# A Mamba-style kernel with a graph layer: 20 of the 128 turned sums of a chunk by ACT's scaled copy and POOL's addition, and the constants in a row ahead of the rows

## The chip, the cores and the metric

The kernel runs on one core of one Trainium2 chip. The metric is the device time of one execution in microseconds (us). Engines: PE is TensorE (matmuls and transposes, into PSUM banks of 128x512 f32), DVE is VectorE, ACT is ScalarE, POOL is GpSimd, and SP is SyncE, which here only issues DMAs. Each runs its own list of instructions in order and waits on semaphores.

## What is computed

All in float32. `x` is 4096x256, `adj` 4096x4096, and T is the length 4096.

```python
a = adj + eye(4096); d = sum(a, axis=1) ** -0.5
x = x + relu(((d[:, None] * a * d[None, :]) @ layernorm(x)) @ W.T + b)
h = layernorm(x) @ W_fc1.T + b_fc1                     # 512 wide
u, z = split(h @ W_in.T, 2)                            # 1024 channels each
u = silu(causal_conv4(u) + conv_b)
dt, B, C = split(u @ W_xproj.T, [32, 48])              # B, C: 16 states
delta = softplus(dt @ W_dt.T + b_dt)
state = exp(delta * A) * state + delta * u * B         # per token, channel, state
y = sum over the 16 states of state * C + u * D
out = x + ((y * silu(z)) @ W_out.T) @ W_fc2.T + b_fc2
```

## The kernel before, in words

**Set-up.** The first part reads all of `adj` once, row tile by row tile (32 tiles of 128 rows, 2 MB each, two buffers), and DVE sums each row (line 1228) for `d`. Beside it PE multiplies the normalized rows of `x` with the graph layer's weights (scaled rows go to `xw_scratch` in HBM), folds weights together, and makes the graph layer's products of the first two chunks. Ahead of that stand PE's 128 small products of `winT` with `b_fc1` (line 908). SP loads `b_fc1` and `winT` (4 MB, semaphore `first_landed`), then the rows; ACT's queue issues the other constants (lines 570 and 573, `const_landed`). PE's first products wait for `first_landed`, the next (line 959) for all constants. DVE makes the taps' weights `taps_w` with 36 small instructions after its last row tile.

**Chunks.** Then come 8 chunks k of 512 tokens. A chunk has 128 units, x = (g * 16 + s) * 4 + q: 2 groups g of 4 channel blocks q, and 16 states s. Of each unit:
- ACT makes the decay, exp(delta * A), into one of two PSUM banks (line 741).
- POOL makes the drive, delta * u * B, into one of four buffers (line 517), so it can be at most four units ahead of the scan: `drive_of` waits for `scanned`.
- DVE runs the scan over 512 tokens (line 1312) into a ring of ten tiles `hbuf`.
- After the four scans of a state, PE turns them (transposes, line 1071), by blocks b of 128 tokens, into one of two banks `bank_t` (b even: 0, odd: 1). This turned state is item n = (g * 16 + s) * 4 + b.
- DVE multiplies the turned state with the column of C and adds it to `yT` (`add_up`, line 1322), five units later: after scan x it does sum n = x - 5. That frees the bank (`t_free`), which PE waits for before it turns item n + 2.

Everything else of a chunk is written out by hand: tables at the top give for each piece the unit x beside which each engine issues it. On PE stand beside the turns: the graph layer's 64 products for chunk k+2 (`GNN_AT`, the last of each half is followed by `own_product`, which reads the own rows `xwi`, at x = 54 and 115), the products for u and z, the convolution by taps, dt, the turns of y and the output products. POOL has the silu products (line 507) at SILU_AT + 4, the pairs of delta and du (lines 500 and 502) at `DU_AT`, and `start_out` (line 494) at x = 44, four additions of `x1` and a bias into `xo`. With the tables' values the silu products stand at 35, 39, 43, 49, 53, 59, 63, 67, 75, 82, 89, 96, 101, 108, 110 and 112, and the pairs at 17, 20, 24, 28, 114, 117, 120 and 123. DVE has four gates per group and, at x = 63 to 65 and 122 to 124, the three parts of `x1` (the graph layer's output with the residual, and its variance). Chunks 0 to 5 do the graph layer's work for chunk k+2; chunk 6 prepares only chunk 7; chunk 7 prepares nothing.

SP's queue goes through the same units: the rows of B, the tiles of `adj` and of `xw` (six buffers), the taps (at x = 21, 32, 42, 52, ...), and at `OWN_AT` = 12 `load_own`: `xin` from `x` and `xwi` from `xw_scratch`, 512 KB each. ACT's loop has a constant lag of 8 (`ACT_LAG`): at its unit x it takes what PE did at x - 8.

```python
                nc.vector.scalar_tensor_tensor(yT[:, g, b, :], bank_t[b % T_BANKS][:], ccol[:, bass.ds((k % 2) * TB + b, 1), s],
                                               yT[:, g, b, :], ALU.mult, ALU.add).then_inc(t_free, 1)
```

In the trace `x` stands for the tile `x1` and `fc_b` for `fc2_b`; `big` holds u, du, z, eight of the ring's tiles, delta and the drives.

## Time and profile before

| | |
|---|---|
| runs | 2333.09, 2339.89, 2340.11 us, median 2339.89 |
| the profiled execution | 2339.03 us, its span 2337.2 us |
| PE clock granted, mean | 0.907 of full speed |
| busy of the span | PE 82%, DVE 93%, ACT 57%, POOL 72% |
| first scan starts at | 344.9 us |
| last scan starts at | 2307.4 us |

Busy shares are means over the set-up and the chunks, which have different limits. A row of the trace gives the engine, the line of the kernel and the operation, the tiles written and read, and what ended the idle time before it. That an engine is idle matters only where it is the one the others wait for. The start of an instruction can lie before the end of the one before it on the same engine, so the step from start to start, and not the duration, says what an instruction costs in a dense stretch.

### The profile page before, as it was taken

Reading aid. Unit: us, or ns where it says so; the run is one execution under the profiler, and the core shown is the slowest. Engines: PE = TensorE matmul, PEld = TensorE weight load, DVE = VectorE, ACT = ScalarE, POOL = GpSimd, SP = SyncE. Lnnn points to the kernel's source line nnn. Section 1 sums busy time; section 2 is a strip of 40 time slices with the busy share of each in tenths; the row PEclk is TensorE's granted clock in tenths of the full one; section 3 lists DMA queues with packets and bytes.
Section 4 is the critical chain, followed back from the end, with each engine's and each line's share of the span. In section 5 each row is a group of like instructions: output and inputs, shape, how many; then the busy total and the mean of one; then the engine's idle time right before and its main releaser. Section 6 shows DMA issues by size and latency. Waiting matters only on the chain. (4 is left out here: it accounts for less than half of the span.)

```text
span 2337.2 us, 31683 instructions
## 1 busy us (share of the span) xinstructions
PE 1919.3 (82%) x9352; PEld 1320.9 (57%) x9352; DVE 2166.1 (93%) x2488; ACT 1331.3 (57%) x2548; POOL 1676.6 (72%) x1419
## 2 busy tenths in 40 slices
PE   5998887988798879887989798878989676867576
PEld 5776734665565556555655565656655443435454
DVE  4577639999999999999999999999999999999996
ACT  0111166657675757565755676566657575756452
POOL 1111139879887889788987988798878897888772
PEclk9999998999799979997999899998999798977676
DMA  8899615772467337733675357624772144211110
GB/s 323 349 414 403 252 37 149 209 193 78 133 194 205 100 104 193 194 107 102 181 200 148 90 153 216 173 78 145 212 200 76 44 105 122 59 35 43 36 36 10
DMA packets 229706, 356.61 MB, mean 153 GB/s; under 512 B 27024, under 2 KB 147472, under 8 KB 224944
## 3 DMA queue, kind: packets, MB, share of 16 engines
q1 hardware_dynamic: 212544, 334.06, 46.9%
q10 hardware_dynamic: 17008, 20.71, 2.7%
q8 instruction: 70, 1.15, 0.2%
q14 instruction: 84, 0.69, 0.1%
HBM read 331.33 MB, written 23.34 MB: 152 GB/s over the span
## 5 line engine op out<-in xcount | busy, mean ns | idle before, releaser
L517 POOL TENSOR_TENSOR big<-big,bcast 128x512 f32<-128x512 f32 x1024 | 1295.3, 1277 | 328.4 <-DVE big L1312 292.5
L1312 DVE TENSOR_TENSOR_SCAN big<-decay,state,big 128x512 f32<-128x512 f32 x922 | 1175.4, 1275 | 27.7 <-POOL big L517 27.5
L741 ACT ACTIVATE decay<-big,amat 128x512 f32<-128x512 f32 x1024 | 707.6, 691 | 708.2 <-DVE big L1312 628.1
L1071 PE MATMUL bank_t<-ident,big 128*128 128x128 f32 x3688 | 698.4, 307 | 265.3 <-DVE yT L1322 249.6
L1071 PEld LDWEIGHTS bank_t<-ident,big 128*128 128x128 f32 x3688 | 476.8, 155 | 599.9 <-DVE yT L1322 385.3
L1322 DVE SCALAR_TENSOR_TENSOR yT<-bank_t,ccol,yT 128x512 f32<-128x512 f32 x1024 | 744.6, 727 | 4.7 <-PE bank_t L1071 4.5
L978 PE MATMUL bank_g<-big,adj_all 128*128 128x256 f32 x1536 | 390.7, 386 | 0.3 <-DMA big<-xw_scratch 0.2
L978 PEld LDWEIGHTS bank_g<-big,adj_all 128*128 128x128 f32 x1536 | 280.2, 195 | 64.4 <-issue 37.8
L1005 PE MATMUL bank_a<-xlnT,win_c 128*128 128x512 f32 x512 | 277.9, 630 | 5.6 <-ACT big L665 4.9
L507 POOL TENSOR_TENSOR big<-big,th 128x512 f32<-128x512 f32 x128 | 163.2, 1276 | 31.0 <-ACT th L669 28.5
L473 POOL TENSOR_TENSOR ud<-ud,mhalf 128x1 f32<-128x1 f32 x32 | 17.6, 549 | 229.2 <-DVE ud L1236 229.2
L1071 PE MATMUL bank_t<-ident,adj_all 128*128 128x128 f32 x408 | 127.5, 313 | 57.5 <-DVE yT L1322 57.2
L1228 DVE TENSOR_REDUCE ud<-big 128x1 f32<-128x4096 f32 x32 | 141.3, 4416 | 33.4 <-DMA big<-in_adj 33.4
L1093 PE MATMUL bank_d<-wout_c,big 128*128 128x256 f32 x512 | 137.3, 394 | 0.0
L1071 PEld LDWEIGHTS bank_t<-ident,adj_all 128*128 128x128 f32 x408 | 61.4, 150 | 128.7 <-DVE yT L1322 92.0
L1312 DVE TENSOR_TENSOR_SCAN adj_all<-decay,state,big 128x512 f32<-128x512 f32 x102 | 130.0, 1275 | 0.0
L1093 PEld LDWEIGHTS bank_d<-wout_c,big 128*128 128x128 f32 x512 | 97.4, 200 | 12.1
L1005 PEld LDWEIGHTS bank_a<-xlnT,win_c 128*128 128x128 f32 x512 | 84.9, 203 | 16.5 <-ACT big L665 8.0
L1062 PE MATMUL bank_a<-dbc,wdt 128*128 128x512 f32 x128 | 71.8, 647 | 22.4 <-ACT big L665 12.7
L500 POOL TENSOR_TENSOR big<-big 128x512 f32<-128x512 f32 x64 | 81.5, 1274 | 5.7 <-ACT big L706 5.7
L502 POOL TENSOR_TENSOR big<-big 128x512 f32<-128x512 f32 x64 | 81.3, 1271 | 5.0
L669 ACT ACTIVATE th<-th 128x512 f32<-128x512 f32 x124 | 76.7, 618 | 0.0
(121 smaller groups left out, 1809.3 us busy)
## 6 DMA issues: line engine op xcount, KB each, us to landing
big<-in_adj SPq DMA_DIRECT2D x32, 2048.0 KB, 9.4
bcast<-b_scratch SPq DMA_DIRECT2D x256, 256.0 KB, 3.6
taps<-pre_scratch SPq DMA_DIRECT2D x224, 256.0 KB, 5.1
adj_all<-in_adjT SPq DMA_DIRECT2D x384, 128.0 KB, 3.4
big<-xw_scratch SPq DMA_DIRECT2D x384, 128.0 KB, 4.1
pre_scratch<-upre ACTq DMA_DIRECT2D x56, 256.0 KB, 5.6
adj_all<-in_adjT SPq DMA_DIRECT2D x32, 256.0 KB, 8.3
taps<-in_adjT SPq DMA_DIRECT2D x32, 256.0 KB, 9.3
```

The lines of the kernel that those rows point to most:

```text
L500: nc.gpsimd.tensor_tensor(delta[:, i, :], delta[:, i, :], du[:, i, :], ALU.add).then_inc(delta_ready, 1)
L502: nc.gpsimd.tensor_tensor(du[:, i, :], delta[:, i, :], u[:, i, :], ALU.mult).then_inc(du_ready, 1)
L507: nc.gpsimd.tensor_tensor(dst, dst, th[:, use % 2, :], ALU.mult).then_inc(silu_done, 1)
L517: nc.gpsimd.tensor_tensor(drive[:, unit % DRV_SLOTS, :], du[:, g * G + q, :], bcast[:, s % B_SLOTS, :], ALU.mult).then_inc(drive_ready, 1)
L741: nc.scalar.activation(decay[unit % DEC_SLOTS][:], delta[:, g * G + q, :], ACT.Exp, scale=amat[:, g * G + q, s:s + 1]).then_inc(decay_read ...
L978: mm = nc.tensor.matmul(bank_g[:, b * C:(b + 1) * C], adj_r[:, s, b * P:(b + 1) * P], xw_r[:, s, :], start=(j == 0 and b == 0), stop=False ...
L1005: mm = nc.tensor.matmul(dst[:], win_c[:, f, c * P:(c + 1) * P], xlnT[:, bass.ds((k % 2) * FT + f, 1), :].rearrange("p o t -> p (o t)"), st ...
L1071: mm = nc.tensor.transpose(bank_t[b % T_BANKS][:, q * P:(q + 1) * P], hbuf[(k * UNITS + n - b + q) % H_SLOTS][:, b * P:(b + 1) * P], ident[:])
L1093: mm = nc.tensor.matmul(dst[:, (b % 2) * C:(b % 2 + 1) * C], zs[:, q, b * P:(b + 1) * P], wout_c[:, g * G + q, :], start=False, stop=(q == ...
L1228: nc.vector.reduce_sum(stat[:, b, 0:1], rows[:, b % 2, :], AX_X).then_inc(rows_free, 1)
L1312: nc.vector.tensor_tensor_scan(hbuf[tile % H_SLOTS], decay[unit % DEC_SLOTS][:], drive[:, unit % DRV_SLOTS, :], state[:, s, g * G + q:g * ...
L1322: nc.vector.scalar_tensor_tensor(yT[:, g, b, :], bank_t[b % T_BANKS][:], ccol[:, bass.ds((k % 2) * TB + b, 1), s], yT[:, g, b, :], ALU.mul ...
```

## The change

- 20 of the 128 turned sums of a chunk leave DVE: the items n with b = 3 of the states s = 6 to 15, in both groups (`by_pool`). ACT copies the turned bank, scaled by the column of C, into one of two new tiles `part_sum` (`copy_of`, beside its unit x = n + 7, before all else of that unit); POOL adds the tile to `yT` (`add_copy`, beside its unit x = n + 11, after all else). DVE does nothing at its step x = n + 5, so at x = 32, 36, ... 68 and 96, 100, ... 124, and at 0 and 4 of the next chunk. POOL's additions stand at x = 38, 42, ... 74 and 102, 106, ... 126, and 2, 6 and 10 of the next chunk.
- PE waits for `copied` where the bank's item went this way, and for `summed` before it turns y of block 3.
- For the room of `part_sum`, `x1` is now the same tile as `xwi`. So the own rows can only be loaded once POOL has read x1 in `start_out`: `OWN_AT` goes from 12 to 52, with a wait for `xo_ready`. The set-up's scaled rows go through the second half of `xo`.
- All constants but `wout` and `wfc2T` are issued by SP in a row ahead of the rows of `adj`, `winT` first. PE's first products wait for all of them. DVE's 36 small instructions stand before the row tiles.

```diff
+BY_POOL = 6
+COPIES = 2
+COPY_LAG = 7
+SUM_LAG = 11
+def by_pool(n):
+    return n % TB == TB - 1 and n // TB % NS >= BY_POOL
+POOL_PER = sum(by_pool(n) for n in range(UNITS))
+DVE_PER = UNITS - POOL_PER
+assert POOL_PER % COPIES == 0
+def order_of(n):
+    return sum(by_pool(m) == by_pool(n) for m in range(n + 1))
...
-OWN_AT = 12
+OWN_AT = 52
...
+        part_sum = sb("part_sum", COPIES, T)
...
+        x1 = xwi
+        xj, xws, xnT = xin, xo[:, 1], xwi
...
-        FIRST = [
+        CONSTS = [
+            (winT, t["winT"].rearrange("(m p) e -> p m e", p=P)),
+            (wfc1, t["wfc1"].rearrange("(m p) f -> p m f", p=P)),
             (bfc1, t["bfc1"]),
-            (winT, t["winT"].rearrange("(m p) e -> p m e", p=P)),
-        ]
-        CONSTS = [
-            (wfc1, t["wfc1"].rearrange("(m p) f -> p m f", p=P)),
             (gnn_w, t["gnn_w"].rearrange("(f p) o -> p f o", p=P)),
...
+            for dst, src in CONSTS:
+                sp.dma_start(dst, src).then_inc(const_landed, 16)
+            sp.wait_ge(pool_const, 4)
+            for dst, src in PADDED:
+                sp.dma_start(dst, src).then_inc(const_landed, 16)
             with sp.Fori(0, NJ // SETUP_SLOTS) as jp:
                 for b in range(SETUP_SLOTS):
                     j = jp * SETUP_SLOTS + b
...
                         if x == OWN_AT:
                             sp.wait_ge(a_full, a_use(k, "xln", FT - 1))
+                            sp.wait_ge(xo_ready, (k + 2) * TB)
                             load_own(k + 2)
...
             sp.wait_ge(a_full, first_use("xln", FT - 1))
+            sp.wait_ge(xo_ready, TB)
             load_own(1)
...
+            def add_copy(k, n):
+                g, s, b, i = n // (NS * TB), n // TB % NS, n % TB, k * POOL_PER + order_of(n)
+                if s == BY_POOL:
+                    pool.wait_ge(t_free, k * DVE_PER + order_of(n - TB))
+                pool.wait_ge(copied, i)
+                pool.wait_ge(summed, i - 1 + COPIES)
+                nc.gpsimd.tensor_tensor(yT[:, g, b, :], yT[:, g, b, :], part_sum[:, order_of(n) % COPIES, :],
+                                        ALU.add).then_inc(summed, 1)
...
+                            n = x - SUM_LAG
+                            if n >= 0 and by_pool(n):
+                                add_copy(k, n)
+                            elif n < 0 and not first and by_pool(n + UNITS):
+                                add_copy(k - 1, n + UNITS)
...
-            for dst, src in CONSTS:
-                act.dma_start(dst, src).then_inc(const_landed, 16)
-            act.wait_ge(pool_const, 4)
-            for dst, src in PADDED:
-                act.dma_start(dst, src).then_inc(const_landed, 16)
             act.wait_ge(const_landed, CONST_ALL)
...
+            def copy_of(k, n):
+                s, b, i = n // TB % NS, n % TB, k * POOL_PER + order_of(n)
+                act.wait_ge(t_full, k * UNITS + n + 1 + TB)
+                act.wait_ge(summed, i)
+                nc.scalar.activation(part_sum[:, order_of(n) % COPIES, :], bank_t[b % T_BANKS][:], ACT.Copy,
+                                     scale=ccol[:, bass.ds((k % 2) * TB + b, 1), s]).then_inc(copied, 1)
...
+                n = x - COPY_LAG
+                if n >= 0 and by_pool(n):
+                    copy_of(k, n)
+                elif n < 0 and not first and by_pool(n + UNITS):
+                    copy_of(k - 1, n + UNITS)
...
-            pe.wait_ge(first_landed, 16 * len(FIRST))
+            pe.wait_ge(const_landed, CONST_ALL)
+            pe.wait_ge(pool_const, 6)
...
@@ -908,9 +963,6 @@
                     mm = nc.tensor.matmul(dst[:, c:c + 1], winT[:, m, c * P:(c + 1) * P], bfc1[:, m:m + 1],
                                           start=(m == 0), stop=(m == KT - 1))
             mm.then_inc(a_full, 1)
-            pe.wait_ge(const_landed, CONST_ALL)
-            pe.wait_ge(pool_const, 6)
...
+            def wait_left(k, n):
+                k, n = (k, n) if n >= 0 else (k - 1, n + UNITS)
+                if by_pool(n):
+                    pe.wait_ge(copied, k * POOL_PER + order_of(n))
+                else:
+                    pe.wait_ge(t_free, k * DVE_PER + order_of(n))
             def turn_h(k, g, s, b, first):
                 n = (g * NS + s) * TB + b
                 if b == 0:
                     pe.wait_ge(scanned, k * UNITS + (g * NS + s + 1) * G + SCAN_FREE)
                 if n >= T_BANKS or not first:
-                    pe.wait_ge(t_free, k * UNITS + n - T_BANKS + 1)
+                    wait_left(k, n - T_BANKS)
...
-                pe.wait_ge(t_free, k * UNITS + ((g + 1) * NS - 1) * TB + b + 1)
+                n = ((g + 1) * NS - 1) * TB + b
+                if by_pool(n):
+                    pe.wait_ge(summed, k * POOL_PER + order_of(n) + COPIES)
+                else:
+                    pe.wait_ge(t_free, k * DVE_PER + order_of(n))
...
+            dve.wait_ge(act_const, 1)
+            nc.vector.tensor_scalar(amat[:], amat[:], -1.0, None, ALU.mult).then_inc(dve_const, 1)
+            dve.wait_ge(const_landed, CONST_ALL)
+            dve.wait_ge(pool_const, 6)
+            nc.vector.tensor_tensor(fold, ident[:, 0:CG], ident[:, CG:2 * CG], ALU.add).then_inc(dve_const, 1)
...
             me.per = 2 * SETUP_SLOTS
             with dve.Fori(0, NJ // SETUP_SLOTS) as jp:
...
-            dve.wait_ge(act_const, 1)
-            nc.vector.tensor_scalar(amat[:], amat[:], -1.0, None, ALU.mult).then_inc(dve_const, 1)
-            dve.wait_ge(const_landed, CONST_ALL)
...
             def add_up(k, n, started):
                 g, s, b = n // (NS * TB), n // TB % NS, n % TB
+                if by_pool(n):
+                    return
                 dve.wait_ge(t_full, k * UNITS + n + 1 + TB)
                 if s == 0:
                     dve.wait_ge(a_free, started + A_BANKS)
                 else:
-                    dve.wait_ge(t_free, k * UNITS + n - TB + 1)
+                    dve.wait_ge(t_free, k * DVE_PER + order_of(n - TB))
                 nc.vector.scalar_tensor_tensor(yT[:, g, b, :], bank_t[b % T_BANKS][:], ccol[:, bass.ds((k % 2) * TB + b, 1), s],
                                                yT[:, g, b, :], ALU.mult, ALU.add).then_inc(t_free, 1)
```

DVE, chunk 0, from the scan x = 31 on. First before, then with the change. `bank_t0` and `bank_t1` are the two banks, `big2` holds the drives, `saved` and `t_full` guard the ring of ten tiles.

```order
L1312 SCALAR_TENSOR_TENSOR big<-decay1,state,big2 128x512 [waits drive_ready,decay_ready]
L1322 SCALAR_TENSOR_TENSOR yT<-bank_t0,ccol,yT 128x512 [waits t_free,t_full]
L1312 SCALAR_TENSOR_TENSOR big<-decay0,state,big2 128x512 [waits drive_ready,decay_ready]
L1322 SCALAR_TENSOR_TENSOR yT<-bank_t1,ccol,yT 128x512 [waits t_free,t_full]
L1312 SCALAR_TENSOR_TENSOR big<-decay1,state,big2 128x512 [waits drive_ready,decay_ready]
L1322 SCALAR_TENSOR_TENSOR yT<-bank_t0,ccol,yT 128x512 [waits t_free,t_full]
L1312 SCALAR_TENSOR_TENSOR big<-decay0,state,big2 128x512 [waits decay_ready,drive_ready,saved,t_full]
L1322 SCALAR_TENSOR_TENSOR yT<-bank_t1,ccol,yT 128x512 [waits t_free,t_full]
L1312 SCALAR_TENSOR_TENSOR big<-decay1,state,big2 128x512 [waits drive_ready,decay_ready]
L1322 SCALAR_TENSOR_TENSOR yT<-bank_t0,ccol,yT 128x512 [waits t_free,t_full]
```

```order
L1377 SCALAR_TENSOR_TENSOR big<-decay1,state,big2 128x512 [waits drive_ready,decay_ready]
L1389 SCALAR_TENSOR_TENSOR yT<-bank_t0,ccol,yT 128x512 [waits t_free,t_full]
L1377 SCALAR_TENSOR_TENSOR big<-decay0,state,big2 128x512 [waits drive_ready,decay_ready]
L1377 SCALAR_TENSOR_TENSOR big<-decay1,state,big2 128x512 [waits drive_ready,decay_ready]
L1389 SCALAR_TENSOR_TENSOR yT<-bank_t0,ccol,yT 128x512 [waits t_free,t_full]
L1377 SCALAR_TENSOR_TENSOR big<-decay0,state,big2 128x512 [waits decay_ready,drive_ready,saved,t_full]
L1389 SCALAR_TENSOR_TENSOR yT<-bank_t1,ccol,yT 128x512 [waits t_free,t_full]
L1377 SCALAR_TENSOR_TENSOR big<-decay1,state,big2 128x512 [waits drive_ready,decay_ready]
L1389 SCALAR_TENSOR_TENSOR yT<-bank_t0,ccol,yT 128x512 [waits t_free,t_full]
L1377 SCALAR_TENSOR_TENSOR big<-decay0,state,big2 128x512 [waits drive_ready,decay_ready]
```

One sum, that of item 27 in bank_t1 at x = 32, is gone between two scans; the same happens at every fourth step after it.

ACT with the change, from unit 33 on: decays, the copy, then what stood there before.

```order
L779 ACTIVATE decay1<-big2,amat 128x512 [waits scanned]
L779 ACTIVATE decay0<-big2,amat 128x512 [waits scanned]
L787 ACTIVATE part_sum<-bank_t1,ccol 128x512 [waits summed,t_full]
L689 ACTIVATE upre<-bank_a1,bin_c 128x512 [waits pre_stored,a_full]
L691 DMA pre_scratch<-upre 128x512 [waits a_free]
L779 ACTIVATE decay1<-big2,amat 128x512 [waits scanned]
L701 ACTIVATE th<-bank_a0,convb 128x512 [waits silu_done,a_full,du_ready]
L703 ACTIVATE big<-bank_a0,convb 128x512
```

The copy stands behind the decay of unit 34 and ahead of the activation of a product and its store; before, that activation followed the decay at once.

POOL with the change, from unit 36 on: drives (L542), silu products (L532), start_out (L519) and the new additions (L552).

```order
L542 TENSOR_TENSOR big2<-big,bcast 128x512 [waits scanned,b_landed1]
L542 TENSOR_TENSOR big2<-big,bcast 128x512 [waits scanned] x2
L552 TENSOR_TENSOR yT<-yT,part_sum 128x512 [waits summed,copied,t_free]
L542 TENSOR_TENSOR big2<-big,bcast 128x512 [waits scanned]
L532 TENSOR_TENSOR big<-big,th 128x512 [waits tanh_ready]
L542 TENSOR_TENSOR big2<-big,bcast 128x512 [waits scanned,b_landed2]
L542 TENSOR_TENSOR big2<-big,bcast 128x512 [waits scanned] x2
L552 TENSOR_TENSOR yT<-yT,part_sum 128x512 [waits summed,copied]
L542 TENSOR_TENSOR big2<-big,bcast 128x512 [waits scanned]
L532 TENSOR_TENSOR big<-big,th 128x512 [waits tanh_ready]
```

The additions come behind the drives of units 38 and 42, so three or four of POOL's other instructions lie between two of them.

SP's queue at the units 48 to 53, before and then with the change: rows of B, taps, and the tiles of the graph layer.

```order
L393 DMA big2<-xw_scratch 128x256
L413 DMA taps<-pre_scratch 32x4x512 [waits a_full,pre_stored]
L413 DMA taps<-pre_scratch 32x4x512 x3
L391 DMA adj_all<-in_adjT 128x256 [waits adj_free]
L393 DMA big2<-xw_scratch 128x256
L398 DMA bcast<-b_scratch 128x512 [waits drive_ready]
L391 DMA adj_all<-in_adjT 128x256 [waits adj_free]
```

```order
L420 DMA bcast<-b_scratch 128x512 [waits drive_ready]
L435 DMA taps<-pre_scratch 32x4x512 [waits a_full,pre_stored]
L435 DMA taps<-pre_scratch 32x4x512 x3
L406 DMA xin<-in_x 128x4x256 [waits xo_ready,a_full]
L407 DMA xwi<-xw_scratch 128x4x256
L413 DMA adj_all<-in_adjT 128x256 [waits adj_free]
L415 DMA big2<-xw_scratch 128x256
```

The own rows, 1 MB, now stand behind the taps and ahead of the tiles of `adj` and `xw` that the products of unit 54 and later read.

## Rows read from the trace of the kernel before

**Rows 1.** Windows of the middle: us, busy of each engine (count), PE clock, DMA share, GB/s.
```profile
1300.00:1550.00 250.00, 216.98 (x1116) 148.72 (x1115) 249.60 (x285) 163.84 (x313) 208.58 (x171) 0.95 0.55 153
```

**Rows 2.** The page's groups by line: busy us, mean ns, idle before and its releaser.
```profile
L517 POOL TENSOR_TENSOR big<-big,bcast 128x512 f32<-128x512 f32 x1024 | 1295.3, 1277 | 328.4 <-DVE big L1312 292.5
L1312 DVE TENSOR_TENSOR_SCAN big<-decay,state,big 128x512 f32<-128x512 f32 x922 | 1175.4, 1275 | 27.7 <-POOL big L517 27.5
L741 ACT ACTIVATE decay<-big,amat 128x512 f32<-128x512 f32 x1024 | 707.6, 691 | 708.2 <-DVE big L1312 628.1
...
L1322 DVE SCALAR_TENSOR_TENSOR yT<-bank_t,ccol,yT 128x512 f32<-128x512 f32 x1024 | 744.6, 727 | 4.7 <-PE bank_t L1071 4.5
...
L1228 DVE TENSOR_REDUCE ud<-big 128x1 f32<-128x4096 f32 x32 | 141.3, 4416 | 33.4 <-DMA big<-in_adj 33.4
```

**Rows 3.** Timeline of DVE: start us, us, line, operation, out<-in, count.
```profile
1504.24 1.28 DVE L1312 TENSOR_TENSOR_SCAN big<-decay,state,big 128x512 f32<-128x512 f32 x1
...
1507.27 0.73 DVE L1322 SCALAR_TENSOR_TENSOR yT<-bank_t,ccol,yT 128x512 f32<-128x512 f32 x1
1507.91 1.28 DVE L1312 TENSOR_TENSOR_SCAN big<-decay,state,big 128x512 f32<-128x512 f32 x1
...
1511.58 1.28 DVE L1312 TENSOR_TENSOR_SCAN big<-decay,state,big 128x512 f32<-128x512 f32 x1
```

**Rows 4.** The load of xwi in the chunks: its issues, and us to landing.
```profile
L385 SPq DMA_DIRECT2D xwi<-xw_scratch x6: 507/507/516, 374.5 to 1604.8; - x6
...
DMA to landing us min/median/max: 6.4/7.4/8.3
```

**Rows 5.** Timeline of POOL: in the bracket the idle time before it and its releaser.
```profile
1505.66 1.27 POOL L517 TENSOR_TENSOR big<-big,bcast 128x512 f32<-128x512 f32 x1 [0.61 <-DVE big L1312]
...
1536.23 1.27 POOL L507 TENSOR_TENSOR big<-big,th 128x512 f32<-128x512 f32 x1
1537.46 2.49 POOL L517 TENSOR_TENSOR big<-big,bcast 128x512 f32<-128x512 f32 x2
...
1547.50 1.28 POOL L500 TENSOR_TENSOR big<-big 128x512 f32<-128x512 f32 x1
...
1550.08 3.74 POOL L517 TENSOR_TENSOR big<-big,bcast 128x512 f32<-128x512 f32 x3
```

**Rows 6.** Groups by form: start_out, ACT's copy of a bank, part 1 of x1.
```profile
L494 POOL TENSOR_TENSOR xo<-x,fc_b 128x256 f32<-128x256 f32 x32 | 22.6, 740 | 1.6 <-DVE xin L1300 1.6
...
L735 ACT ACTIVATE xo<-bank_d 128x512 f32<-128x512 f32 x32 | 18.6, 580 | 25.8 <-PE bank_d L1093 25.8
...
L1264 DVE SCALAR_TENSOR_TENSOR x<-bank_g,dinv,gnn_b 128x256 f32<-128x256 f32 x26 | 11.3, 476 | 9.1 <-PE bank_g L989 9.1
```

**Rows 7.** Line 1277, part 2 of x1: shortest, median and longest ns.
```profile
L1277 DVE SCALAR_TENSOR_TENSOR x<-x,xin x16: 678/693/1781, 282.3 to 1817.7; 128x512 f32<-128x512 f32 x16
```

**Rows 8.** Timeline of PE, from the taps' product of unit 47.
```profile
1431.97 1.06 PE L1030 MATMUL bank_a<-taps,taps_w 128*32 128x512 f32 x8
...
1446.11 1.03 PE L989 MATMUL bank_g<-xwi,ident 128*128 128x256 f32 x4
1446.97 0.60 PE L1071 MATMUL bank_t<-ident,big 128*128 128x128 f32 x4
```

**Rows 9.** Timeline of SyncE's queue at step 52.
```profile
1433.15 1.75 SPq L413 DMA_DIRECT2D taps<-pre_scratch  x4
```

**Rows 10.** DMA queues in the first 60 us: packets, MB, share of 16 engines.
```profile
q1 hardware_dynamic: 3120, 17.30, 73.6%
q10 hardware_dynamic: 3040, 1.55, 9.2%
```

**Rows 11.** Timeline of PE at the start, its first products and the next.
```profile
15.52 14.67 PE L908 MATMUL bank_a<-xo,big 128*128 128x1 f32 x68 [15.52 <-DMA big<-in_winT]
...
27.70 15.29 PE L908 MATMUL bank_a<-xo,big 128*128 128x1 f32 x71
...
52.51 2.07 PE L959 MATMUL bank_g<-big,state 128*128 128x512 f32 x2 [9.52 <-DMA wdt<-in_wdtT]
```

More of the change, by code:

```diff
@@ L550, in _ @@
             chunk(NCH - 1, last=True)
+            for n in range(UNITS - SUM_LAG, UNITS):
+                if by_pool(n):
+                    add_copy(NCH - 1, n)
         @block.scalar
@@ L879, in _ @@
             chunk(NCH - 1, last=True)
+            for n in range(UNITS - COPY_LAG, UNITS):
+                if by_pool(n):
+                    copy_of(NCH - 1, n)
             for h in range(TB // 2):
@@ L1221, in _ @@
             dve.sem_inc(rows_free, 2)
+            dve.wait_ge(act_const, 1)
[3 more added lines that the diff above has]
+            nc.vector.tensor_tensor(fold, ident[:, 0:CG], ident[:, CG:2 * CG], ALU.add).then_inc(dve_const, 1)
+            for c in range(2, TAPS):
+                dve.wait_ge(dve_const, c)
+                nc.vector.tensor_tensor(fold, fold, ident[:, c * CG:(c + 1) * CG], ALU.add).then_inc(dve_const, 1)
+            dve.wait_ge(dve_const, TAPS)
+            for i in range(CT):
+                for c in range(TAPS):
+                    nc.vector.tensor_scalar(taps_w[:, i, c, :], fold, convw[:, i, c:c + 1], None, ALU.mult).then_inc(dve_const, 1)
             me.per = 2 * SETUP_SLOTS
@@ L1240, in _ @@
                 me.leave(NJ // SETUP_SLOTS)
-            dve.wait_ge(act_const, 1)
-            nc.vector.tensor_scalar(amat[:], amat[:], -1.0, None, ALU.mult).then_inc(dve_const, 1)
-            dve.wait_ge(const_landed, CONST_ALL)
-            dve.wait_ge(pool_const, 6)
-            nc.vector.tensor_tensor(fold, ident[:, 0:CG], ident[:, CG:2 * CG], ALU.add).then_inc(dve_const, 1)
-            for c in range(2, TAPS):
-                dve.wait_ge(dve_const, c)
-                nc.vector.tensor_tensor(fold, fold, ident[:, c * CG:(c + 1) * CG], ALU.add).then_inc(dve_const, 1)
-            dve.wait_ge(dve_const, TAPS)
-            for i in range(CT):
-                for c in range(TAPS):
-                    nc.vector.tensor_scalar(taps_w[:, i, c, :], fold, convw[:, i, c:c + 1], None, ALU.mult).then_inc(dve_const, 1)
             me.per = 3 * TB
```

10 lines of the change are left out of this document (5 added, 5 removed).

## The prediction

> **What bounds the kernel now.** I read the windows first. In a stretch from the middle of the chunks the reader should see VectorE (DVE) busy for 249.60 of 250 us, GpSimd (POOL) for 208.58, TensorE (PE) for 216.98 and ScalarE (ACT) for 163.84 [rows 1]. So each instruction that leaves DVE there shortens the chunk, until another engine is short of time. Then the groups by line: 1024 scans of 1.275 us and 1024 turned sums of 0.727 us fill DVE, 1024 drives of 1.277 us are POOL's main load, and DVE's idle time ahead of its scans is 27.7 us in all [rows 2], almost all of it before the first chunk is under way. Then the timeline, for what an instruction costs when another follows at once: the scan that follows a sum starts 0.64 us after the sum did (1507.27 to 1507.91), and four units take 7.34 us (1504.24 to 1511.58), 1.83 each [rows 3]. A chunk with its layer norm work takes 246 us: the own rows are loaded once per chunk, six times from 374.5 to 1604.8 [rows 4].
>
> **The term it is made for.** 20 sums leave DVE in each of 8 chunks, 160 x 0.64 = 102.4 us, 12.8 per chunk. The bounds are 0.60 (if scan follows scan at 1.23, the pace of POOL's like instructions [rows 5], and not at 1.19, the step from a scan to what follows) and 0.73, its busy time; I take 0.64.
>
> **What POOL can give.** POOL's instructions follow each other at 1.23 us (1536.23 to 1537.46), a pair of delta and du costs 2.58 (1547.50 to 1550.08) [rows 5], and the four additions that start xo cost 4 x 0.70 = 2.8 [rows 6]. The added sum has the drive's form, so 1.23. Over a chunk POOL would still fit. But POOL may be only four units ahead. In the rows, drive 1505.66 starts as the scan of 1504.24 ends and is done at 1506.93, and the scan that needs it, four units on, starts at 1511.58 [rows 3, 5]: POOL's lead is at most 4.6 us. Where it has more extra work than that, DVE waits. I add up both engines over the two crowded stretches, from a unit where the lead is full.
> - Units 96 to 123: POOL has 28 drives, 5 silu products and 6 of the new sums, 39 x 1.23 = 48.0, and four pairs, 10.3: 58.3 us. DVE has 28 x 1.83 = 51.3, less 7 skipped sums (steps 96, 100 to 120), 4.5, plus parts 1 and 2 of x1, 0.8 + 0.7 from [rows 6, 7]: 48.3. The difference of 10.0 less the lead of 4.6 is a **wait of 5.4 us**.
> - Units 35 to 62: POOL has 28 drives, 6 silu products and 7 new sums, 41 x 1.23 = 50.4, and xo's 2.8: 53.2. DVE has 51.3 - 4.5 = 46.8. Less the lead, a **wait of 1.8 us**.
>
> Without the new sums, and with all of its own back on DVE, both differences are below zero (50.9 against 52.8, 44.6 against 51.3), which fits a DVE without idle time in the middle of the kernel. After either stretch POOL gains 0.6 us per plain unit and the lead is full again.
>
> So a chunk with all its work gains 12.8 - 5.4 - 1.8 = 5.6 us, and six of them 33.6. Chunk 6 has no x1 parts: 12.8 - 6.9 - 1.8 = 4.1. Chunk 7 prepares nothing: four silu products, the pairs at 114 to 123 and xo's additions fall away, so there is no wait: 12.8. At the very end the sum of unit 127 goes through ACT and POOL, 0.6 + 1.23 in place of 0.73: -1.2. Together 49.3 us, where the first term promised 102.
>
> **What ACT and PE have to do.** The scaled copy is bounded by 0.58 us (ACT's copies of 512 from a bank [rows 6]) and 0.69 (its scaled exp [rows 2]); 20 of them are 14 us on an engine with some 86 us idle in 250. What counts is the order. Bank 1 was given back by DVE's sum right after the scan of step n+5, some 0.7 us behind its end. Now ACT first makes decay n+7 (0.69), then the copy: 1.4 us behind the same end. PE then turns four tiles (0.6 [rows 8]), done at 2.1; DVE wants them after scan, sum, scan, at 1.19 + 0.64 + 1.19 = 3.0. So there is 0.9 us to spare in each of 160 handovers, and the cost is nothing unless ACT or PE is later than that.
>
> Around units 48 to 54 PE is short: from the taps' product of unit 47 to the own product of unit 54 it takes 14.1 us (1431.97 to 1446.11 [rows 8]), some 1.9 a unit, where DVE would now take (4 x 1.83 - 0.64)/4 = 1.67. The own rows are now loaded at step 52, behind four tap loads (1433.15, 1.75 us of issue [rows 9]); the load takes 6.4 to 8.3 us to land [rows 4], and 1 MB of taps ahead at 391 GB/s (17.30 MB in 73.6% of 60 us [rows 10]) may add 2.6. It lands 11 to 13 us after the taps' product, which is when PE wants it; the adjacency tile of unit 54 is behind it too. SP's queue, which was free of it there, gets later by 1 us. Before, at step 12, all this was hidden by some 80 us. DVE may already be waiting for POOL then, and feels PE only about 1 us late. I take 0.8 us per chunk, 4.8 in six, with bounds 0 and 3 per chunk.
>
> Contention is taken at nothing. The x1 addition with its two SBUF inputs takes 678 ns at best, 693 at the median, 1781 at most, while drives and scans keep their lengths [rows 2, 7]. The Trainium skill ("SBUF — State Buffer", Who interferes with whom) says that a VectorE instruction with two SBUF inputs and a GpSimd instruction that reads SBUF exclude each other, and the later blocks for the whole instruction. By that rule the added POOL sums could hold up each of the twelve x1 additions of the six chunks by up to 1.1 us more, 13 us, and the sum would be 2302 and not 2289; scans and sums take one input from PSUM and would be spared.
>
> **The start.** PE's first 128 small products begin at 15.52, when winT lands beside everything else, and end at 42.99; then PE stands still until 52.51, when the last constant lands [rows 11]. The constants on ACT's queue had shared the DMA engines with the rows. Now PE waits for all constants, which come alone: 4.19 MB of winT at 391 GB/s 10.7 us, the others 9.2% of 60 us = 5.5 [rows 10], some 2 to start and 2 to land: about 20. With 27.5 for the products, PE goes on at 47.5, **5.0 us earlier**. Bounds: all landed at 15.5 gives +9.5; at 33, as late as the old queue was done issuing, -8. I take 5.0 since the same bytes and packets are counted in the rows. The row sums (4.4 us each [rows 2]) start later, behind 5 us of small instructions; they have PE's 27.5 us of products and its first tile to catch up in, and if that didn't do, DVE would be seen late there and up to 5 us of the gain would go. DVE's 36 small instructions move from the end of the set-up, where DVE idles anyway, to before the rows: nothing gained there. The own load of chunk 1 waits for POOL's start_out(0), some 2 us later, and is wanted over 10 us after.
>
> **Sum.** 2339.0 (the profiled execution, within 0.9 of the median of the runs) - 49.3 + 4.8 - 5.0 = **2289.5 us**.
>
> **Rivals.**
> - **PE and the own load set the pace.** PE is 217 of 250 us busy and gets denser; the load has no room. For: 14.1 us for 7 units. Against: PE's waits and POOL's fall in the same stretches and don't add. At 3.5 us per chunk, 21 in place of 4.8: 2306; at 5, 2315.
> - **The handover, and slower than before.** If ACT's copy comes too late, PE's next turn, and behind it every turn and product of PE, waits, and DVE at its sum of step n+7. The point from which it decides is 0.9 us of lateness; from 1.2 on (160 x 0.3 = 48) the gain is gone. For: ACT has two activations of a product (1.2 us, two of the copy's kind) beside copies at units 106 and 110, and with exp tables to load at 109. Against: most copies have little beside them. At 1.4 us, 80 in all: 2369; if a third are at 1.9, 2342.
> - **No limit by POOL.** If silu products slip in where I count none and the lead is longer, 102.4 + 5.0 - 1.2 comes off: 2233. Against: the counts of both stretches.
> - **The change gives nothing:** PE or POOL lose it all, 2333 to 2346.
>
> **Chances.** Forecast (2270 to 2303) 0.62, PE's pace (2304 to 2325) 0.16, slower through the handover 0.10, nothing 0.07, no limit 0.05. A difference of 0.3%, 7 us, is about what a measurement of this kernel can tell from none. Faster: 0.62 + 0.16 + 0.05, and a little of the fourth = 0.84; same 0.05; slower 0.11. The range takes the forecast's bounds and the first rival: 2266 to 2324.
>
> **What would show it.** DVE idle ahead of scans, released by POOL, of 6 to 8 us in each of seven chunks, at units 116 to 124 and 52 to 62, and none in the last; chunk length near 241; POOL busy near 97% where DVE waits; PE's first tile near 48 and not 52.5. It is wrong if DVE waits for PE's turned banks by more than 10 us in all, if PE waits at the own product for over 2 us, or if DVE stays busy throughout.

## The result, and the profile after

The change takes 2323.48 us (median of 4 runs, 2322.29 to 2324.32) beside 2338.58 for the kernel before on the same chip: ratio 0.9933, 95% interval [0.9921, 0.9945]. It is faster, by 15 us where the forecast said 49, and just inside the upper end of the range (2324). That it lies inside is luck: the top of the range came from the rival of PE's pace and the own load, and it wasn't the own load that took the time. The spans give the same difference, 2337.2 to 2322.5, and the starts of the first scans of the chunks say where it lies:

| stretch, us | before | after | difference | forecast |
|---|---|---|---|---|
| to the first scan | 344.9 | 339.9 | -5.0 | -5.0 |
| chunks 0 to 5 together | 1482.8 | 1490.6 | **+7.8** | -28.8 |
| chunk 6 | 240.7 | 239.2 | -1.5 | -4.1 |
| chunk 7, to its last scan | 239.0 | 224.5 | -14.5 | -12.8 |
| behind the last scan | 29.8 | 28.3 | -1.5 | +1.2 |

So the sums taken off DVE pay in chunk 7 alone; a chunk with all its work is longer than before (chunk 4: 246.3 to 247.7). The page after, its groups by line (as [rows 2]):

```profile
L542 POOL TENSOR_TENSOR big<-big,bcast 128x512 f32<-128x512 f32 x1024 | 1289.1, 1280 | 147.3 <-DVE big L1377 131.4
L1377 DVE TENSOR_TENSOR_SCAN big<-decay,state,big 128x512 f32<-128x512 f32 x922 | 1167.8, 1276 | 70.4 <-POOL big L542 67.1
...
L1389 DVE SCALAR_TENSOR_TENSOR yT<-bank_t,ccol,yT 128x512 f32<-128x512 f32 x864 | 631.2, 731 | 16.5 <-PE bank_t L1131 16.1
...
L552 POOL TENSOR_TENSOR yT<-yT,part_sum 128x512 f32<-128x512 f32 x160 | 204.5, 1278 | 6.5 <-ACT part_sum L787 6.4
...
L787 ACT ACTIVATE part_sum<-bank_t,ccol 128x512 f32<-128x512 f32 x160 | 106.9, 668 | 6.7 <-PE bank_t L1131 6.7
```

Scans, drives and sums kept their lengths. DVE's idle time ahead of scans rose from 27.7 to 70.4 us, and ahead of sums from 4.7 to 16.5. The middle window (as [rows 1]):

```profile
1300.00:1550.00 250.00, 215.99 (x1108) 150.78 (x1107) 241.81 (x264) 173.04 (x329) 230.07 (x191) 0.92 0.54 152
```

DVE counts as busy for 241.8 of 250 us, but part of that is no work. Line 1342, part 2 of `x1` (as [rows 7]; shortest, median, longest ns):

```profile
L1342 DVE SCALAR_TENSOR_TENSOR xwi<-xwi,xin x16: 692/1630/6317, 277.3 to 1820.8; 128x512 f32<-128x512 f32 x16
```

These 16 additions take 49.1 us, before 16.4: **32.7 us more**. The six behind unit 64 take 5.44 to 6.32 us (before 1.39 to 1.41), the six behind unit 123 1.62 or 1.63 (before 0.68). DVE at unit 64 of chunk 4, timeline:

```profile
1452.24 1.28 DVE L1377 TENSOR_TENSOR_SCAN big<-decay,state,big 128x512 f32<-128x512 f32 x1
1453.43 6.32 DVE L1342 SCALAR_TENSOR_TENSOR xwi<-xwi,xin 128x512 f32<-128x512 f32 x1
1459.67 1.27 DVE L1377 TENSOR_TENSOR_SCAN big<-decay,state,big 128x512 f32<-128x512 f32 x1
```

And POOL in the same stretch:

```profile
1450.51 3.81 POOL L542 TENSOR_TENSOR big<-big,bcast 128x512 f32<-128x512 f32 x3
1454.19 1.35 POOL L552 TENSOR_TENSOR yT<-yT,part_sum 128x512 f32<-128x512 f32 x1
1455.42 1.34 POOL L542 TENSOR_TENSOR big<-big,bcast 128x512 f32<-128x512 f32 x1
1456.64 1.34 POOL L532 TENSOR_TENSOR big<-big,th 128x512 f32<-128x512 f32 x1
1457.86 1.34 POOL L542 TENSOR_TENSOR big<-big,bcast 128x512 f32<-128x512 f32 x1
1461.02 1.27 POOL L542 TENSOR_TENSOR big<-big,bcast 128x512 f32<-128x512 f32 x1 [1.82 <-DVE big L1377]
```

POOL goes on back to back until its lead of four drives is full again and it must wait for a scan: it ends at 1459.20, and the addition ends 0.55 us later, at 1459.75. An addition that needs 0.68 us alone stood through the rest of one POOL instruction and four whole ones. Before, POOL had nearly its full lead at this unit and met the addition with one instruction.

Behind unit 123 it is otherwise. DVE and POOL there, first with the change and then before:

```profile
1573.57 1.62 DVE L1342 SCALAR_TENSOR_TENSOR xwi<-xwi,xin 128x512 f32<-128x512 f32 x1
...
1573.37 4.16 POOL L542 TENSOR_TENSOR big<-big,bcast 128x512 f32<-128x512 f32 x3
```

```profile
1571.37 0.68 DVE L1277 SCALAR_TENSOR_TENSOR x<-x,xin 128x512 f32<-128x512 f32 x1
...
1568.90 6.71 POOL L517 TENSOR_TENSOR big<-big,bcast 128x512 f32<-128x512 f32 x5
```

POOL is back to back in both, and DVE gets in between two drives. With the change the addition starts 0.20 us behind a drive, waits for its end and makes the next one take 1.70 us; before, it started with a drive, took its 0.68 us, and that drive took 1.81.

### The profile page after: what moved, and what is told of

The parts are those of the page before. It is cut to its first block and busy times, and to the rows that moved or that the text cites. A ratio compares the mean times of both kernels' runs of the same rounds, so it can differ in the third digit from the quotient of the medians.

```text
span 2322.5 us, 32010 instructions
## 1 busy us (share of the span) xinstructions
PE 1898.2 (82%) x9352; PEld 1325.7 (57%) x9352; DVE 2099.0 (90%) x2328; ACT 1413.2 (61%) x2708; POOL 1858.0 (80%) x1579
## 5 line engine op out<-in xcount | busy, mean ns | idle before, releaser
L542 POOL TENSOR_TENSOR big<-big,bcast 128x512 f32<-128x512 f32 x1024 | 1289.1, 1280 | 147.3 <-DVE big L1377 131.4
L1377 DVE TENSOR_TENSOR_SCAN big<-decay,state,big 128x512 f32<-128x512 f32 x922 | 1167.8, 1276 | 70.4 <-POOL big L542 67.1
L1131 PE MATMUL bank_t<-ident,big 128*128 128x128 f32 x3688 | 689.3, 306 | 279.3 <-DVE yT L1389 175.0
L1131 PEld LDWEIGHTS bank_t<-ident,big 128*128 128x128 f32 x3688 | 482.5, 155 | 592.6 <-DVE yT L1389 228.5
L1389 DVE SCALAR_TENSOR_TENSOR yT<-bank_t,ccol,yT 128x512 f32<-128x512 f32 x864 | 631.2, 731 | 16.5 <-PE bank_t L1131 16.1
L1030 PE MATMUL bank_g<-big,adj_all 128*128 128x256 f32 x1536 | 396.5, 391 | 1.8 <-DMA big<-xw_scratch 1.8
L1057 PE MATMUL bank_a<-xlnT,win_c 128*128 128x512 f32 x512 | 270.5, 615 | 2.4 <-ACT big L703 1.7
L552 POOL TENSOR_TENSOR yT<-yT,part_sum 128x512 f32<-128x512 f32 x160 | 204.5, 1278 | 6.5 <-ACT part_sum L787 6.4
L532 POOL TENSOR_TENSOR big<-big,th 128x512 f32<-128x512 f32 x128 | 164.4, 1284 | 31.0 <-ACT th L707 28.5
L787 ACT ACTIVATE part_sum<-bank_t,ccol 128x512 f32<-128x512 f32 x160 | 106.9, 668 | 6.7 <-PE bank_t L1131 6.7
L1114 PE MATMUL bank_a<-dbc,wdt 128*128 128x512 f32 x128 | 71.4, 642 | 20.0 <-ACT big L703 8.6
L525 POOL TENSOR_TENSOR big<-big 128x512 f32<-128x512 f32 x64 | 81.6, 1276 | 5.7 <-ACT big L744 5.7
```

What stands on the lines that cost most here:

```text
L532: nc.gpsimd.tensor_tensor(dst, dst, th[:, use % 2, :], ALU.mult).then_inc(silu_done, 1)
L542: nc.gpsimd.tensor_tensor(drive[:, unit % DRV_SLOTS, :], du[:, g * G + q, :], bcast[:, s % B_SLOTS, :], ALU.mult).then_inc(drive_ready, 1)
L552: nc.gpsimd.tensor_tensor(yT[:, g, b, :], yT[:, g, b, :], part_sum[:, order_of(n) % COPIES, :], ALU.add).then_inc(summed, 1)
L787: nc.scalar.activation(part_sum[:, order_of(n) % COPIES, :], bank_t[b % T_BANKS][:], ACT.Copy, scale=ccol[:, bass.ds((k % 2) * TB + b, 1), ...
L1030: mm = nc.tensor.matmul(bank_g[:, b * C:(b + 1) * C], adj_r[:, s, b * P:(b + 1) * P], xw_r[:, s, :], start=(j == 0 and b == 0), stop=False ...
L1057: mm = nc.tensor.matmul(dst[:], win_c[:, f, c * P:(c + 1) * P], xlnT[:, bass.ds((k % 2) * FT + f, 1), :].rearrange("p o t -> p (o t)"), st ...
```

## The experiments

**Theory A**: DVE's addition with both operands in SBUF can't run beside POOL's instructions, which read SBUF, and the new sums keep POOL busy where it stands. **Theory B**: the change is limited by POOL's lateness and the banks' handover, and the long addition only takes the place of a wait that would come anyway.

**x1 from PSUM.** Part 2 is changed so that it has one operand in PSUM. For that part 1 leaves its result in the bank, and part 2 follows it at once, behind units 63 and 122 instead of 64 and 123; the scans, drives and sums keep their order.

```diff
-                        mm = nc.vector.scalar_tensor_tensor(x1[:, 2 * h + b, :], src[:, b * C:(b + 1) * C],
+                        dst = x1[:, 2 * h + b, :] if first else src[:, b * C:(b + 1) * C]
+                        mm = nc.vector.scalar_tensor_tensor(dst, src[:, b * C:(b + 1) * C],
...
+                        nc.vector.scalar_tensor_tensor(x1[:, pair, :], bank_g[:].rearrange("p (b c) -> p b c", b=2), 0.0,
+                                                       xin[:, pair, :], ALU.max, ALU.add).then_inc(g_taken, 1)
```

> The changed kernel with part 2 of x1 reading one input from PSUM: part 1 leaves its result in bank_g, part 2 follows at once (max with 0, plus xin) and writes x1. Nothing else differs. Theory A (in the changed kernel the addition with two SBUF inputs can't start while POOL's instructions follow each other, and stood for 6.3 us at unit 64 of a full chunk where it stood 1.4 before): the part takes about 0.7 us, and each of six full chunks gives back 4.3 us at unit 64 and up to 1 at unit 123, so 25 to 31 us less than the changed kernel's 2323.5: 2293 to 2299. Theory B (that wait only stood where DVE would have waited for POOL's drives anyway, since POOL has no lead left at unit 63): the wait moves to the scans behind it, and the time falls by 10 us or less, to 2313 or more.

Measured: 2294.07 us, ratio 0.9803 [0.979, 0.9817]. All twelve additions take 0.69 us, also where POOL is back to back (the one at 1434.22 in the midst of three drives, 1431.72 to 1435.50); chunks 0 to 5 take 1458.2 us together in place of 1490.6. DVE's waits in it:

```profile
DVE big L1387 <- POOL big L542: 67.9, 52, 18.1
...
DVE yT L1399 <- PE bank_t L1131: 20.7, 28, 2.1
```

The waits for drives are those of the change (67.1), so the long addition had not stood in their place: theory B falls.

**The same form in the kernel before.**

> The kernel before with the same PSUM form of part 2 of x1. Theory A: its twelve additions in the chunks took 1.0 us in the mean, mostly 1.4 at unit 64, and take 0.7 then; 4 to 8 us less than the kernel before, 2331 to 2335. Theory B: the form makes no difference, 2338.6.

Measured: 2332.21 us, ratio 0.9971 [0.9961, 0.9981]. So some 6 of the 29 us of the run above are the form's own, 1.0 us per full chunk (0.71 of it is 1.40 to 0.69 at unit 64); 23 are the change's.

**No sums moved.** `BY_POOL = 16`: DVE does all 1024 sums, and the late own load, the shared tile and the constants in a row stay.

> The changed kernel with no sum on POOL (BY_POOL = 16): what is left is the constants in a row, x1 in the tile of xwi, and the own rows loaded at step 52. Theory A: the first scan starts 5 us earlier and nothing else costs anything, 2333 to 2335. Rival: the late own load and the shared tile cost DVE or PE waits in the six full chunks, 1 to 3 us each, 2340 to 2352.

Measured: 2334.82 us, ratio 0.9981 [0.9972, 0.9991]. First scan at 339.8, full chunks as before (246.3 to 246.5, the first 250.7 against 250.8). So these parts cost the chunks nothing, and at the medians (2338.29 beside it) the new start gives 3.5 us.

**POOL's additions left out.** `add_copy` only counts up `summed`; yT lacks these sums. ACT's copies stay.

> The changed kernel without POOL's 160 additions (left out; ACT's copies and all waits stay). It shows what the handover to ACT costs by itself. Theory A: 160 x 0.65 = 104 us come off the kernel before, and 5 of the start, less 1.5 us per chunk of late turned banks around unit 109, some 12: 2240 to 2248. Rival (the copies hold up PE everywhere): 2265 or more.

Measured: 2257.17 us, ratio 0.9657 [0.9642, 0.9672]; full chunks 236.7 to 237.8. It lies 9 us above theory A's range and below the rival's. The addition behind unit 64 takes 0.66 or 0.67 us, but that behind unit 123 still takes 1.62 to 1.64: the 0.9 us more there don't come of the new sums' load on POOL, but of where in a drive the addition now falls. The waits say what comes next when POOL is out of the way:

```profile
DVE big L1376 <- POOL big L542: 29.8, 7, 18.1
DVE yT L1388 <- PE bank_t L1130: 26.2, 26, 2.4
```

**Four additions without use, near unit 64 and ahead of it.** On the kernel without moved sums POOL adds four times per chunk into the free tile; the two kernels differ in the place alone.

```diff
-BY_POOL = 6
+BY_POOL = 16
+EXTRA_AT = [61, 62, 64, 65]
...
+                            if x in EXTRA_AT:
+                                i = k * len(EXTRA_AT) + EXTRA_AT.index(x)
+                                pool.wait_ge(summed, i + COPIES)
+                                nc.gpsimd.tensor_tensor(part_sum[:, i % COPIES, :], du[:, g * G + q, :], bcast[:, s % B_SLOTS, :],
+                                                        ALU.add).then_inc(summed, 1)
```

> The change without its sums (as in the run without sums: all 1024 sums by DVE, no part_sum in use; chunks of 246.3 us, the x1 addition of L1342 1.78 us at most), and in every chunk 4 additions more on POOL, of du and bcast into the free tile, at POOL's units 61, 62, 64 and 65. Nobody reads what they write. POOL runs up to four tiles ahead of DVE, so they come while DVE is near unit 61 and POOL has 5.1 us to catch up when DVE reaches the x1 addition behind unit 64. Theory A (a DVE addition with both operands in SBUF stands still until POOL runs dry): the addition behind unit 64 takes 4 to 7 us, and full chunks get 2.5 to 5 us longer, 248.8 to 251.3; six such chunks, 2350 to 2365 us. Theory B (what counts is how much POOL does, not when): POOL has room for 4 additions, the addition behind unit 64 stays under 2 us, chunks at 246.3 to 247, 2334 to 2339 us.

The second has `EXTRA_AT = [52, 53, 54, 56]`.

> The same 4 additions per chunk, at POOL's units 52, 53, 54 and 56: DVE has 8 to 12 units left to unit 64, in which POOL gains about 0.7 us each and is dry again by then. Theory A: the addition behind unit 64 stays under 2 us, chunks within 1 us of 246.3, 2334 to 2341 us. A rival to A by which any extra work on POOL slows DVE alike gives this kernel the same loss as the one with the additions near unit 64.

Measured: near, 2346.28 us, ratio 1.0025 [1.0012, 1.0039], full chunks 248.6 to 248.8, behind unit 64 3.70 to 3.72 us; early, 2334.85, ratio 0.9982 [0.9972, 0.9991], chunks 246.3 or 246.4 (one 247.1), 1.40 or 1.41 us. The near kernel came out some 4 us below A's range, since the addition's 3.7 us are below the 4 to 7 I gave it; the sign and the place are A's. The near one, DVE and then POOL:

```profile
1465.44 3.71 DVE L1348 SCALAR_TENSOR_TENSOR xwi<-xwi,xin 128x512 f32<-128x512 f32 x1
```

```profile
1463.67 2.49 POOL L543 TENSOR_TENSOR big<-big,bcast 128x512 f32<-128x512 f32 x2
1466.11 1.26 POOL L533 TENSOR_TENSOR big<-big,th 128x512 f32<-128x512 f32 x1
1467.34 1.27 POOL L543 TENSOR_TENSOR big<-big,bcast 128x512 f32<-128x512 f32 x1
1470.43 1.27 POOL L543 TENSOR_TENSOR big<-big,bcast 128x512 f32<-128x512 f32 x1 [1.82 <-DVE big L1383]
```

Again POOL ends (1468.61) and the addition 0.54 us behind it (1469.15). What DVE stands through here are the drives and silu products with which POOL catches up, the ordinary work of every chunk; the extra additions only made it late. The early kernel, POOL and then DVE:

```profile
1452.67 1.26 POOL L533 TENSOR_TENSOR big<-big,th 128x512 f32<-128x512 f32 x1
1454.05 1.27 POOL L543 TENSOR_TENSOR big<-big,bcast 128x512 f32<-128x512 f32 x1
1457.14 1.27 POOL L543 TENSOR_TENSOR big<-big,bcast 128x512 f32<-128x512 f32 x1 [1.82 <-DVE big L1383]
```

```profile
1454.46 1.41 DVE L1348 SCALAR_TENSOR_TENSOR xwi<-xwi,xin 128x512 f32<-128x512 f32 x1
```

The same four additions, made some nine units sooner, cost nothing.

**POOL waits for itself.** What was left of A: does DVE need a POOL that waits for work, or only a gap? The change, with three kinds of waits more:

```diff
+                if 64 <= unit < 72:
+                    pool.wait_ge(drive_ready, k * UNITS + unit + DRIVE_FREE)
...
+                                if 64 <= x < 72:
+                                    pool.wait_ge(drive_ready, k * UNITS + x + 1 + DRIVE_FREE)
                                 add_copy(k, n)
+                                if 64 <= x < 72:
+                                    pool.wait_ge(summed, k * POOL_PER + order_of(n) + COPIES)
```

> The change itself, with the one addition that POOL, at its units 64 to 71, waits for the end of its own instruction before (drive before drive, and before and after the sum's addition of unit 66). Between its delta and du products such a wait shows a step of 1.36 us in place of 1.23, so POOL leaves a gap of some 0.13 us between instructions there, while DVE stands at the x1 addition of unit 64. Theory A1 (DVE gets in as soon as POOL isn't back to back, as at unit 123, where the addition took 1.62 us): the addition behind unit 64 takes 1.4 to 2.9 us in place of 5.4 to 6.3, and the six chunks get 3 to 4.5 us shorter each: 2297 to 2306 us. Theory A2 (DVE gets in only when POOL has run dry and waits for DVE): the addition stays at 5.5 to 6.8 us, 2323 to 2328 us.

Measured: 2300.18 us, ratio 0.9837 [0.9821, 0.9853]; full chunks 242.4 to 242.9, the additions behind unit 64 0.67 to 1.67 us. Chunk 4 of it, POOL and then DVE:

```profile
1434.61 1.27 POOL L544 TENSOR_TENSOR big<-big,bcast 128x512 f32<-128x512 f32 x1 [0.17 <-POOL big L544]
1436.05 1.84 POOL L544 TENSOR_TENSOR big<-big,bcast 128x512 f32<-128x512 f32 x1 [0.17 <-POOL big L544]
1437.97 1.28 POOL L554 TENSOR_TENSOR yT<-yT,part_sum 128x512 f32<-128x512 f32 x1
```

```profile
1436.10 0.67 DVE L1348 SCALAR_TENSOR_TENSOR xwi<-xwi,xin 128x512 f32<-128x512 f32 x1
```

Here DVE came with POOL's drive, took its 0.67 us, and it was the drive that stood still, 1.84 us in place of 1.27. That was between two drives, where DVE also got in without a gap at unit 123. Chunk 3 shows more, DVE and then POOL:

```profile
1193.29 1.67 DVE L1348 SCALAR_TENSOR_TENSOR xwi<-xwi,xin 128x512 f32<-128x512 f32 x1
```

```profile
1193.15 1.27 POOL L544 TENSOR_TENSOR big<-big,bcast 128x512 f32<-128x512 f32 x1 [0.17 <-POOL big L544]
1194.50 1.60 POOL L554 TENSOR_TENSOR yT<-yT,part_sum 128x512 f32<-128x512 f32 x1
1196.18 1.27 POOL L544 TENSOR_TENSOR big<-big,bcast 128x512 f32<-128x512 f32 x1
```

The addition stands through the drive, gets in ahead of the new sum's addition, and that one takes 1.60 us. In the change itself, in the same chunk, DVE stood at the same place between a drive and that addition and didn't get in (6.12 us); the step from one to the other was 1.23 us there and is 1.35 here. So 0.12 us more in the step are enough. Chunks 2 and 5 show the same. That is A1: 23 us come back for a few waits and with no work removed.

**The rest of the loss: how many sums, and when the copy comes.** Four versions with `x1` from PSUM, and one without POOL's additions.

> The change with the x1 addition from PSUM (2294 us) and 16 sums for ACT and POOL instead of 20 (BY_POOL 8). The sums given back cost DVE 4 x 0.64 = 2.6 us per chunk; what POOL's lateness and the handovers at the banks still take from a full chunk of that kernel is about 241.8 - 233.6 = 8 us. If that loss grows evenly with the sums, a fifth of it comes back (1.6 us) and a full chunk takes 242.8, in all 2302 us. If it is the last sums of each half that make POOL late, 3 us or more come back, and the time is 2294 or less. Range 2288 to 2304.

> The change with the x1 addition from PSUM (2294 us) and ACT's copy one unit earlier (COPY_LAG 6 instead of 7), so that at unit 109 the copy stands ahead of the table load instead of behind it and the next decay. If the handover of the bank costs 1.2 us per chunk there and nothing else comes of it, 2294 - 8 x 1.2 = 2284 us; if POOL's lateness takes the time again, 2290 to 2294; if the earlier copy makes ACT wait for the turned state at every sum, decays come late and it is over 2296.

> The same with 22 sums (BY_POOL 5): by the first theory 2286, by the second 2291 to 2297; taken 2287 to 2293.

> The fastest version so far (x1 addition from PSUM, COPY_LAG 6: 2291 us with 20 sums) with 24 sums for ACT and POOL (BY_POOL 4). From 16 to 20 sums this kernel gained 9.6 us, 2.4 us per sum and execution, where a sum less is worth 5.1 us to DVE (8 chunks of 0.64); the rest POOL's lateness takes. If POOL only takes the same half again, 4 sums more give 2281. If POOL bounds each half's end from here on (its lead of four tiles is used up at units 38 to 62 and 102 to 126, and an addition costs POOL 1.23 us where it saves DVE 0.64), 0.59 us are lost per sum added where POOL is already late: 2291 to 2305. I take the second to hold in a part of the units: 2286 to 2296.

> The same with 20 sums and without POOL's additions (yT lacks these sums; ACT still makes the scaled copies and PE and DVE wait for them as before). This is the prediction's case without POOL's limit and without contention: my sum for it is 233.6 us per full chunk, 225 for chunk 7, about 2233 us in all, and 2228 less the PSUM form's own 1 us per chunk. The same edit to the change itself gave 2257, with 237.5 us per full chunk. If the handover of the banks took that difference, it is now 2235 to 2245; if something else did (decays late by ACT's work, matmuls late), 2245 to 2255.

| kernel (x1 from PSUM) | us | ratio to before |
|---|---|---|
| 16 sums, copy at n + 7 | 2303.7 | 0.9848 [0.9828, 0.9868] |
| 20 sums, copy at n + 7 | 2294.1 | 0.9803 [0.979, 0.9817] |
| 20 sums, copy at n + 6 | 2290.7 | 0.9792 [0.9772, 0.9813] |
| 22 sums, copy at n + 6 | 2292.6 | 0.979 [0.9772, 0.9808] |
| 24 sums, copy at n + 6 | 2296.5 | 0.9816 [0.9798, 0.9834] |
| 20 sums, n + 6, POOL's additions left out (yT lacks them) | 2259.5 | 0.9658 [0.9642, 0.9674] |

From 16 to 20 sums a sum gives 2.4 us, half of the 5.1 that it takes off DVE; beyond 20 there is no gain. The copy a unit earlier was to give 10 us and gave nothing that the intervals tell apart: at unit 109 the wait for the bank went from 1.45 to 0.89 us, and a wait for the drive of 0.69 stood behind it. Without POOL's additions it gives nothing either, 2259.5 against 2257.2, and misses its range. The copy does have a part in the banks' lateness: with it a unit earlier, DVE's waits for turned banks fell from 20.7 to 11.7 us. But the medians differ by only 3.4 us; the waits for drives rose from 67.9 to 71.4, and where the rest went I can't assign.

The places of those waits are in the change's own trace, DVE in chunk 4 (bracket: idle before, releaser):

```profile
1417.51 1.28 DVE L1377 TENSOR_TENSOR_SCAN big<-decay,state,big 128x512 f32<-128x512 f32 x1 [0.85 <-POOL big L542]
1428.58 1.28 DVE L1377 TENSOR_TENSOR_SCAN big<-decay,state,big 128x512 f32<-128x512 f32 x1 [0.51 <-POOL big L542]
1435.97 1.28 DVE L1377 TENSOR_TENSOR_SCAN big<-decay,state,big 128x512 f32<-128x512 f32 x1 [0.50 <-POOL big L542]
...
1543.90 0.75 DVE L1389 SCALAR_TENSOR_TENSOR yT<-bank_t,ccol,yT 128x512 f32<-128x512 f32 x1 [1.45 <-PE bank_t L1131]
...
1559.81 1.28 DVE L1377 TENSOR_TENSOR_SCAN big<-decay,state,big 128x512 f32<-128x512 f32 x1 [1.37 <-POOL big L542]
1562.24 1.28 DVE L1377 TENSOR_TENSOR_SCAN big<-decay,state,big 128x512 f32<-128x512 f32 x1 [0.51 <-POOL big L542]
1567.28 1.28 DVE L1377 TENSOR_TENSOR_SCAN big<-decay,state,big 128x512 f32<-128x512 f32 x1 [1.92 <-POOL big L542]
```

And PE ahead of the sum of 1543.90 (unit 109):

```profile
1540.13 1.13 PE L1114 MATMUL bank_a<-dbc,wdt 128*128 128x512 f32 x2 [1.03 <-ACT big L703]
1541.09 0.60 PE L1131 MATMUL bank_t<-ident,big 128*128 128x128 f32 x4
1541.53 1.89 PE L1030 MATMUL bank_g<-big,adj_all 128*128 128x256 f32 x8
1543.26 0.38 PE L1131 MATMUL bank_t<-ident,big 128*128 128x128 f32 x2
```

Here PE waits 1.03 us for ACT's work on u and z and then has eight graph products ahead of the turn. Before, the same order of PE made DVE wait 0.23 us at this sum; now DVE has skipped one sum ahead of it and comes sooner. This is read from the trace; no run moves these products.

## Why the prediction was off

The account of chunk 4, beside the forecast of a full chunk: sums off DVE -12.8 (-12.8); DVE's waits for drives, seven of 0.34 to 1.92, 6.0 (7.2); the x1 additions 6.32 + 1.62 against 1.39 + 0.68, 5.9 (0); waits for turned banks 1.45 + 0.29 + 0.23 against 0.23, 1.7 (0); own load and PE 0 (0.8). Together +0.8 where +1.3 is measured; 0.5 us are spread over many units, and I can't assign them.

- **The step that failed is "Contention is taken at nothing".** I read that drives and scans kept their lengths and that the additions took 678 to 1781 ns [rows 2, 7], and took those lengths over into a kernel in which POOL is late. Behind unit 64 they had been measured with POOL near its full lead, where one drive was all that the addition could meet; and the six of 1.39 to 1.41 us there, twice the shortest, already held a wait of 0.7 us that the median of 693 ns hides (the 1781 ns are from the set-up). The term measured 32.7 us in the trace, and taking the cause away gave 23 us (own waits) or 29 (PSUM, 6 of them the form's own). Put in with 32.7, it alone takes the sum from 2289.5 to 2322. The other misses nearly cancel: waits for turned banks +11.6, the own load -4.8, POOL's waits -9.5, chunk 7 -1.7, the end -2.7, waits of scans for ACT's decays +3.5, which stood nowhere in the sum, and some 5 us that I can't assign (0.5 of them in chunk 4).
- The Trainium skill ("SBUF — State Buffer", Who interferes with whom) says that an instruction of VectorE with two SBUF inputs and one of GpSimd that reads SBUF exclude each other, and that the one that came first keeps the other out for its whole length. At unit 123 the trace agrees, +0.94 us. At unit 64 it differs, and the measurement decides: the wait was the rest of one instruction and four whole ones, because POOL's next instruction went first each time. My 1.1 us each, 13 in all, was one instruction long and so too small there.
- **0.64 us per sum** was within its bounds: in chunk 7, where DVE waits for no drive, 20 sums gave 14.5 us, 0.72 each, near the upper bound of 0.73.
- **POOL's lead** held. I forecast 1.8 us of waits in the first stretch of a full chunk and 5.4 in the second; chunk 4 shows 1.86 and 4.1. In all DVE's waits for drives rose by 42.4 us (67.1 + 2.8 - 27.5, the 2.8 ahead of the scans into adj_all), forecast 51.9 (7.2 in six chunks, 8.7 in chunk 6).
- **The handover** at nothing was wrong, if small in time. DVE waits for turned banks for 16.1 us, 11.6 more than before, above the 10 us that I had named as a sign of error. The longest wait of a full chunk, 1.45 us at unit 109, is put down by the trace to PE's and ACT's order there; the run with the earlier copy shows that the copy has a part in these waits too. Once POOL's additions are out of the way they are 26.2 us.
- **The own load** cost nothing, where I took 4.8 us (and 14.1 us for seven units are 2.0 each, not 1.9). Its landing took 8.2 to 9.3 us in the chunks, but the own product didn't wait for it (1444.04, straight behind a graph product's 1.08 us from 1443.12).
- **The start** gave 5.0 in the two traces compared, as forecast, but to the tenth that is luck. PE went on 5.9 us earlier, not 5.0; the twelve kernels here with the new set-up start their first scan anywhere from 339.5 to 343.8 us, the two with the old one at 342.8 and 344.9; and the run without moved sums gained 3.5 us. PE's first products start at 19.30, the next at 46.62:

```profile
19.30 27.47 PE L963 MATMUL bank_a<-xo,big 128*128 128x1 f32 x128 [19.30 <-DMA wdt<-in_wdtT]
46.62 2.06 PE L1011 MATMUL bank_g<-big,state 128*128 128x512 f32 x2
```

- **The end** became 1.5 us shorter, not 1.2 longer.
- The rival **No limit by POOL** gave 2233; with POOL's additions left out it is 2257. Of the 24 us between them DVE's waits for turned banks are 21.7 (26.2 against 4.5), and waits for decays 4.1.

What stays open: the 5 us above, and why DVE got in at unit 123 where POOL had no gap either. The traces narrow it. Wherever DVE got in without a gap in the chunks (behind unit 123, in every kernel with the old form of the addition), one drive followed another. Wherever it stood on (the change and the near additions, behind unit 64), POOL went from one kind of instruction to another: drive, new sum, silu product. No run tests that, so it isn't known whether at unit 64 the addition needed POOL to run dry or only two drives in a row.
